# Per-tile and per-part waits at the seams of a three-stage float32 kernel, an early table load, and two moved layernorm pieces

### What does this kernel compute?

```python
x = x + cross_attention(layernorm(x), ctx, ctx, weights, bias, mask)  # 256 queries, 4096 keys per batch
x = x + self_attention(layernorm(x), Wq, Wk, Wv, Wout, bout)          # 16 heads of 16
x = x + routed_ffn(layernorm(x), Wr, br, Wup, ..., Wdown, bdown)      # 64 experts of 64, all tokens

# cross attention
attn = softmax(q @ k.T / 0.72) * mask
y = (attn @ v + bias) @ weights
# self attention, output projection
y = a @ Wout.T + bout
# routed ffn
scores = softmax(x @ Wr + br)
fs = grouped_top(scores)              # sorted per expert, groups of 64 tokens, the best groups kept
h = silu(x @ Wup + bup) * (x @ Wgate + bgate) * fs
y = h @ Wdown + fs @ bdown
```

### Which lines change?

- `turn_x`, `turn_queries` and `turn`: the transposes of a normalized pair of tiles run tile by tile, each after a wait for its own tile, where they waited for both and ran by column half.
- `project` (cross attention), `project_output` (self attention) and `router`: the two chains that read only the high part of the activations come first, the chain with their low part last, with the wait for the low part ahead of it. The first project call on the banks of the last turn keeps its wait for both.
- Turn 0 of the cross attention: `layernorm(1)` (two tiles) stands right after the inverse roots in block 5, not at the end of block 6.
- Self attention: the inverse roots for the last batch (11 small VectorE operations) go from pair 6 of step 1 to pair 2 of step 2.
- Feed-forward: after the square root ScalarE runs a one-column Silu into an unread tile, ahead of the first high part.

```diff
@@ -319,9 +319,9 @@
 
     def turn_x(self, pe, b, ps):
         SQ = self.SQ
-        pe.wait_ge(self.xn_done, self.NQ * (b + 1))
-        for c in range(self.DC):
-            for t in range(self.NQ):
+        for t in range(self.NQ):
+            pe.wait_ge(self.xn_done, self.NQ * b + t + 1)
+            for c in range(self.DC):
                 last = self.nc.tensor.transpose(ps[:, c * SQ + t * P:c * SQ + (t + 1) * P],
                                                 self.XN[:, t, c * P:(c + 1) * P], self.ident[:])
         last.then_inc(self.xturned, 1)
@@ -903,6 +903,7 @@
                             ln.variances(dve, NQ, NQ * B)
                     if first and j == B + 1:
                         ln.inverses(dve, NQ, NQ * B, 1)
+                        layernorm(1)
                     if isinstance(i, int) and i == 1 and j == 3:
                         dve.wait_ge(whi_done, 1)
                         nc.vector.tensor_tensor(w_lo[:], w_raw[:], w_hi[:].bitcast(F32), ALU.subtract).then_inc(wlo_done, 1)
@@ -912,7 +913,7 @@
                                                 ).then_inc(prep.wlo_done, 1)
                     if weighing and j == NJ - 2:
                         row_sums(i - 1)
-                    if more and j == NJ - 2:
+                    if more and not first and j == NJ - 2:
                         layernorm(i + 1)
                     if scoring and not more:
                         if j == LN_MOMENTS:
@@ -1005,13 +1006,13 @@
         @block.tensor
         def _(pe):
             def turn_queries(b):
-                pe.wait_ge(xn_done, NQ * (b + 1))
                 if isinstance(b, int) and b == 0:
                     pe.wait_ge(ident_in, 16)
 
                 wait(pe, plo_done, tiles(b - 2, NJ - 2, NQ - 1))
-                for c in range(DC):
-                    for t in range(NQ):
+                for t in range(NQ):
+                    pe.wait_ge(xn_done, NQ * b + t + 1)
+                    for c in range(DC):
                         last = nc.tensor.transpose(psX[:, c * SQ + t * P:c * SQ + (t + 1) * P], XN[:, t, c * P:(c + 1) * P], ident[:])
                 last.then_inc(xturned, 1)
 
@@ -1070,11 +1071,16 @@
                 last.then_inc(pv_done, 1)
 
             def project(b, psW=psW):
-                pe.wait_ge(otlo_done, DC * (b + 1))
+                if psW is psW_last:
+
+                    pe.wait_ge(otlo_done, DC * (b + 1))
+                pe.wait_ge(othi_done, DC * (b + 1))
                 pe.wait_ge(wlo_done, 1)
                 for t in range(NQ):
                     n = 0
-                    for a, w in ((oT_hi, w_hi), (oT_lo, w_hi), (oT_hi, w_lo)):
+                    for a, w in ((oT_hi, w_hi), (oT_hi, w_lo), (oT_lo, w_hi)):
+                        if a is oT_lo:
+                            pe.wait_ge(otlo_done, DC * (b + 1))
                         for c in range(DC):
                             last = nc.tensor.matmul(psW[t], a[:, c, t * P:(t + 1) * P], w[:, c, :],
                                                     start=(n == 0), stop=(n == 3 * DC - 1))
@@ -1460,7 +1466,7 @@
                     if i == 1 and p == 2:
                         ln.moments(dve, 3 * NQ, NT)
                         ln.variances(dve, 3 * NQ, NT)
-                    if i == 1 and p == PAIRS - 2:
+                    if i == 2 and p == 2:
                         ln.inverses_alone(dve, 3 * NQ, NT, 2)
                     if i == 1 and p == PAIRS - 1:
                         dve.wait_ge(wohi_done, 1)
@@ -1534,11 +1540,13 @@
                 last.then_inc(oturned, 1)
 
             def project_output(b):
-                pe.wait_ge(otlo_done, b + 1)
+                pe.wait_ge(othi_done, b + 1)
                 pe.wait_ge(wolo_done, 1)
                 for t in range(NQ):
                     n = 0
-                    for a, w in ((oT_hi, wo_hi), (oT_lo, wo_hi), (oT_hi, wo_lo)):
+                    for a, w in ((oT_hi, wo_hi), (oT_hi, wo_lo), (oT_lo, wo_hi)):
+                        if a is oT_lo:
+                            pe.wait_ge(otlo_done, b + 1)
                         for c in range(DC):
                             last = nc.tensor.matmul(psN[:, t * D:(t + 1) * D], a[:, c, t * P:(t + 1) * P], w[:, c, :],
                                                     start=(n == 0), stop=(n == 3 * DC - 1))
@@ -1673,6 +1681,7 @@
         br = sb("br", [E, 1])
         bup = sb("bup", [P, NC])
         bgate = sb("bgate", [P, NC])
+        unread = sb("unread", [P, 1])
         diag = sb("diag", [P, E])
         tq_of = sb("tq_of", [P, TQ // 2])
         with ExitStack() as reused:
@@ -1712,6 +1721,7 @@
         up_done = sem("up_done")
         gate_done = sem("gate_done")
         silu_done = sem("silu_done")
+        silu_table = sem("silu_table")
         logits_done = sem("logits_done")
         logits_saved = sem("logits_saved")
         logits_turned = sem("logits_turned")
@@ -1828,6 +1838,9 @@
 
 
             ffx.ln.roots(act, 1, slice(NT - ffx.NQ, NT))
+
+            act.wait_ge(ffx.ln.std_done, 1)
+            nc.scalar.activation(unread[:], ffx.ln.std[:, NT - 1:NT], ACT.Silu).then_inc(silu_table, 1)
             ffx.hi_part(act, LAST, psX)
             act.wait_ge(small_in, 96)
             act.wait_ge(logits_done, 1)
@@ -1886,11 +1899,14 @@
 
         @block.tensor
         def _(pe):
-            def router(h):
+            def router(h, batches):
 
                 cols = slice(h * BANK, (h + 1) * BANK)
                 n = 0
-                for a, b in ((wr_hi, xT_hi), (wr_hi, xT_lo), (wr_lo, xT_hi)):
+                pe.wait_ge(ffx.hi_done, batches)
+                for a, b in ((wr_hi, xT_hi), (wr_lo, xT_hi), (wr_hi, xT_lo)):
+                    if b is xT_lo:
+                        pe.wait_ge(ffx.lo_done, batches)
                     for k in range(DC):
                         last = nc.tensor.matmul(psR[0:E, cols], a[:, k, :], b[:, k, cols],
                                                 start=(n == 0), stop=(n == 3 * DC - 1))
@@ -1926,15 +1942,13 @@
                     hidden(c + 1, 1)
 
 
-            pe.wait_ge(ffx.lo_done, LAST)
             pe.wait_ge(wr_lo_done, 1)
-            router(0)
+            router(0, LAST)
             pe.wait_ge(wlo_done, 1)
             project(psU, 0, 0, 0)
             ffx.turn(pe, LAST, XN, psX)
             project(psG, 0, 1, 0)
-            pe.wait_ge(ffx.lo_done, LAST + 1)
-            router(1).then_inc(logits_done, 1)
+            router(1, LAST + 1).then_inc(logits_done, 1)
             project(psU, 0, 0, 1).then_inc(up_done, 1)
             project(psG, 0, 1, 1).then_inc(gate_done, 1)
             pe.wait_ge(logits_saved, 1)
```

### What does the profiler show before the change?

One profiled execution on the slowest core, in us unless ns is written; L12 is line 12 of the kernel. 1 busy time (PEld: TensorE's weight loads), 2 busy tenths in 40 slices (PEclk: granted clock), 3 DMA queues, 4 the chain that ended last, 5 costly groups with the idle time before them and its releaser, 6 DMA issues. The chain is left out here.

```text
span 643.8 us, 10999 instructions
## 1 busy us (share of the span) xinstructions
PE 618.5 (96%) x3738; PEld 502.5 (78%) x3738; DVE 468.2 (73%) x770; ACT 336.0 (52%) x544; POOL 262.8 (41%) x189
## 2 busy tenths in 40 slices
PE   8989999999999898999988999999999999999997
PEld 6669989998988897777755788887887776777785
DVE  5877786576696777876666598878887345888855
ACT  3477667648775773877764623332232223454552
POOL 3489859968985461100001222122221321343430
PEclk9999999999999999999999999999999999999999
DMA  8766747765753540000001211111112443676622
GB/s 263 249 224 249 265 161 258 254 242 195 249 216 127 187 164 15 24 2 2 1 3 25 66 34 49 49 49 50 33 50 68 150 142 102 211 232 218 228 60 73
DMA packets 33464, 84.31 MB, mean 131 GB/s; under 512 B 5136, under 2 KB 12880, under 8 KB 33424
## 3 DMA queue, kind: packets, MB, share of 16 engines
q1 hardware_dynamic: 33424, 83.78, 38.6%
HBM read 82.45 MB, written 1.31 MB: 130 GB/s over the span
## 5 line engine op out<-in xcount | busy, mean ns | idle before, releaser
L963 POOL TENSOR_TENSOR xa_probs<-xa_probs,xa_mask 128x512 f32<-128x512 f32 x64 | 92.6, 1469 | 38.5 <-ACT xa_probs L673 35.0
L1868 POOL TENSOR_TENSOR fx_w_lo<-fx_w_raw,fx_w_hi 128x512 fp32r<-128x512 f32 x31 | 42.8, 1382 | 141.3 <-ACT fx_w_hi L1813 141.3
L2053 DVE SCALAR_TENSOR_TENSOR ff_G<-ff_psG,ff_bgate,ff_G 128x1024 f32<-128x1024 f32 x32 | 41.1, 1283 | 47.9 <-PE ff_psG L1906 33.1
L1817 ACT ACTIVATE ff_G<-ff_psU,ff_bup 128x1024 f32 (+1 forms) x32 | 35.7, 1116 | 65.3 <-PE ff_psU L1906 65.2
L801 DVE TENSOR_TENSOR xa_pT_lo<-xa_psP,xa_pT_hi 128x512 fp32r<-128x512 f32 x64 | 41.1, 683 | 36.5 <-ACT xa_pT_hi L681 36.4
L968 POOL TENSOR_TENSOR xa_vals_lo<-xa_vals_raw,xa_vals_hi 128x1024 fp32r<-128x1024 f32 x24 | 63.1, 2631 | 5.8 <-ACT xa_vals_hi L663 5.8
L1878 POOL TENSOR_TENSOR ff_d_lo<-ff_d_raw,ff_d_hi 128x256 fp32r<-128x256 f32 x32 | 34.4, 1077 | 65.7 <-ACT ff_d_hi L1824 65.7
L681 ACT ACTIVATE xa_pT_hi<-xa_psP 128x512 fp32r<-128x512 f32 x64 | 34.7, 596 | 46.2 <-PE xa_psP L1025 46.2
L2059 DVE TENSOR_TENSOR ff_h_lo<-ff_G,ff_h_hi 128x1024 fp32r<-128x1024 f32 x32 | 41.6, 1302 | 19.3 <-ACT ff_h_hi L1827 17.4
L1813 ACT ACTIVATE fx_w_hi<-fx_w_raw 128x512 fp32r<-128x512 f32 x31 | 19.6, 632 | 54.0 <-PE ff_psG L1906 35.9
L794 DVE TENSOR_TENSOR split_lo<-xa_keysT_raw,split_hi 128x1024 fp32r<-128x1024 f32 (+1 forms) x30 | 44.6, 1494 | 4.3 <-ACT split_hi L657 2.1
(11 more groups left out here) (384 smaller groups left out, 1569.5 us busy)
## 6 DMA issues: line engine op xcount, KB each, us to landing
xa_mask<-in_mask SPq DMA_DIRECT2D x32, 512.0 KB, 4.2
xa_vals_raw<-in_ctx_ SPq DMA_DIRECT2D x32, 512.0 KB, 3.6
ff_scores<-fs_scratch SPq DMA_DIRECT2D x64, 256.0 KB, 3.3
xa_keysT_raw<-in_ctxT SPq DMA_DIRECT2D x30, 512.0 KB, 3.5
fx_w_raw<-in_up_gate SPq DMA_DIRECT2D x32, 256.0 KB, 2.6
ff_d_raw<-in_down SPq DMA_DIRECT2D x32, 128.0 KB, 2.9
X<-in_x SPq DMA_DIRECT2D x4, 256.0 KB, 7.0
xa_vals_raw<-in_ctxT SPq DMA_DIRECT2D x2, 512.0 KB, 7.6
```

What stands on the lines that cost most here:

```text
L963: nc.gpsimd.tensor_tensor(probs[:, j % 2, q, :], probs[:, j % 2, q, :], mask[:, j % 2, q, :], ALU.mult).then_inc(masked, 1)
L1868: nc.gpsimd.tensor_tensor(w_lo[:, s], w_raw[:, s], w_hi[:, s].bitcast(F32), ALU.subtract).then_inc(wlo_done, 1)
L2053: nc.vector.scalar_tensor_tensor(row(c), psG[:], bgate[:, c:c + 1], row(c), ALU.add, ALU.mult).then_inc(gated, 1)
```

### How long did it take before?

| | |
|---|---|
| time, median of 3 runs | 644.46 us (643.78 to 645.15) |
| profiled execution, its own time | 645.85 us |
| profiled execution, span | 643.8 us |
| PE busy | 618.5 us (96%) |
| VectorE (DVE) busy | 468.2 us (73%) |
| ScalarE (ACT) busy | 336.0 us (52%) |
| GpSimd (POOL) busy | 262.8 us (41%) |
| granted TensorE clock | 0.998 |

### Did it help?

About level: a run takes 0.47% less time than it did.

The changed kernel took 641.01 us (median of 10 runs, 640.02 to 644.33) where the kernel before took 644.94 us (median of 10 runs, 643.44 to 645.73). The ratio is 0.9953, 95% interval 0.9938 to 0.9969: about 3.0 us faster (2.0 to 4.0). The ratio compares the means of the ten runs (641.75 and 644.75 us); the medians lie 3.9 us apart, because three runs of the changed kernel took 643.6 to 644.3 us, at granted clocks of 0.994 to 0.997, and the other seven 640.0 to 641.6 us. The profiled execution took 641.6 us with a span of 639.5 us.

A forecast was written before the change was run, and what follows sets the result against it. PE, busy 618.5 of 643.8 us and working in order, was taken as the bound. Gains of 0.8 + 0.4 + 0.5 + 0.8 + 0.2 + 0.4 - 0.1 = 3.0 us gave 641.5 us, between 640.1 and 643.6.

The forecast's parts named there:

- the first silu: Feed-forward start: the 1.28 us table load moves to where ScalarE waits for transposes, so about 0.8 us of PE's wait goes.
- the projections: High-part matmuls run inside waits for low parts: 0.5 us gained at the last cross projection, 0.5 and 0.3 at output projections.
- the moved layernorm: Turn 0, one block up: 1.4 us or more gone, 0.7 lost at score copies; one stall loses 0.3; 0.4 gain taken.
- the moved inverse roots: Self attention: the 1.1 us wait for the maximum mostly goes, worth 0.55; about 0.65 lost in step 2; net loss 0.1.
- The transposes by tile and the second router: Feed-forward start: transposes by tile and the second router's low part behind the high ones give 0.4 us more.
- Transposes by tile: Ahead of the feed-forward: running the transposes by tile gives 0.2 us.

### Why was the prediction right, and where two of its steps missed?

The prediction was 641.5 us, 3.0 us less than before, and the kernel took 641.01 us, a ratio of 0.9953 (0.9938 to 0.9969): 3.0 us less by the means of ten runs each, 3.9 by the medians. The steps on the first silu and on the projections were right. That the sum came out so near is in part luck: the moved layernorm lost 0.64 us in the profiled execution where a gain of 0.4 was taken, the moved inverse roots won 0.60 where a loss of 0.1 was, and these errors of 1.0 and 0.7 us cancelled to 0.3.

**The main cause of the gain** is that TensorE, busy for 96% of the time and taking its work in order, no longer stands still at five seams. By the time between the same matmuls in the two traces, the start of the feed-forward gave 1.30 us, the two last output projections 0.99, the last cross projection 0.46, and the moved inverse roots 0.60 net; the transposes ahead of the feed-forward added 0.07. Against this the end of turn 0, with the moved layernorm, was 0.64 us longer in the profiled execution. Together 2.8 us.

**The first silu.** The step was that a load of ScalarE's function table of 1.28 us stood ahead of it and that about 0.8 us of TensorE's wait would go. The transposes by tile and the second router were to give 0.4 us more. Right, both: the whole stretch gave 1.30 us, and with the early one-column Silu alone (it pulls the load ahead to where ScalarE waits for the transposes), the kernel was 0.8 us faster (644.28 against 644.87 us, ratio 0.9988, interval 0.9979 to 0.9997), and this stretch 0.86 us shorter, which leaves 0.44 us for the others. The trace has the load at the same 1.28 us at both places, so it was moved and not removed. The Trainium skill, "ScalarE: Activation LUTs", "What ACT_TABLE_LOAD costs", gives about 1283 ns for every table set; the trace agrees.

**High parts first.** The step was that the first tile's four high-part matmuls fit into each wait for the low part, 0.5 us at the cross projection, 0.5 and 0.3 us at the output projections. Right in mechanism; 0.46, 0.49 and 0.50 us came. The last was put at its wait of 0.3 us, too small: the view of waits counts from the end of the matmul before, and matmuls there last 0.39 us but start 0.23 us apart when none waits, so a wait costs more than its row says. It does not matter that the last chain still waits for the low part: the cross projection's wait is still 0.68 us of 1.16, but 0.48 us of work is behind it. With this part alone in the kernel before, the same stretches were 0.48, 0.49 and 0.48 us shorter, and that of the second router, at the start of the feed-forward, 0.22; the kernel took 642.96 us (ratio 0.9962, interval 0.9948 to 0.9975).

**Transposes by tile.** 0.2 us was expected ahead of the feed-forward and 0.07 came. The wait in front of them fell from 0.81 to 0.51 us, but what follows took most of that back. In turn 0 the first tile's transposes ran 1.3 us early (with the layernorm at its old place) and gained nothing, because the split behind them needs both tiles. This part of the change was not run alone.

**The moved layernorm: the first step that missed.** The prediction took a gain of 0.4 us, between a larger gain without a stall and a loss of 0.3 with one stall. The profiled execution of the changed kernel had one stall, and the stretch was 0.64 us longer than before, twice the price: the two normalizations took 1.78 us, the second ended with a GpSimd operation that had started 0.35 us after the first, and the score copy behind them let TensorE wait 1.75 us. It is a race. In another profile with the layernorm at the same place GpSimd started 0.15 us later, counted from the same VectorE instruction, the pair took 0.74 us, and the stretch was 1.17 us shorter, which is 0.53 us less than before the change. With GpSimd's operation held until the pair was done, the pair took 0.74 us, TensorE's wait fell from 1.75 to 0.72 us and the stretch from 16.48 to 15.64 us; that shows the cause of the stall. What the move is worth on the whole is not settled. With the layernorm back in its old place the stretch was 15.89 us, as before the change (15.84), but the old place has a race of its own and took 15.29 us in one profile; and the kernel took 640.90 us, 0.1 us under the changed kernel's 641.01, with overlapping intervals. How often the stall comes in executions that were not profiled is not known. The Trainium skill, "SBUF — State Buffer", "SBUF: two separate sides", says that VectorE in a two-port mode and GpSimd take a shared pair of ports by an exclusive lock for a whole instruction, and that the other blocks. The traces agree: the stalled normalizations end with the GpSimd operation, at 3.17 us for two of them where 0.74 us is their undisturbed time.

**The moved inverse roots: the second step that missed, and the one with the wrong sign.** The prediction gave only 0.55 us for TensorE's wait of 1.1 us for the maximum, since it took the exponential that was running to be next in line, and set 0.65 us of loss at the new place against it. The loss was seen nearly rightly (0.78 us). But the stretch with the wait was 1.38 us shorter. The timeline of the changed kernel there has these rows:

```profile
272.34 1.03 ACT L1399 ACTIVATE sa_probs<-sa_psE 128x1024 f32<-128x1024 f32 x1 [0.26 <-PE sa_psE L1506]
...
275.25 0.40 PE L389 MATMUL sa_psS<-pr_kq 64*128 64x256 f32 x4
...
275.75 1.03 ACT L1399 ACTIVATE sa_probs<-sa_psE 128x1024 f32<-128x1024 f32 x1
...
276.04 1.07 PE L1523 MATMUL sa_psO<-sa_probs,sa_v 128*32 128x256 f32 x16
```

The weighing at 276.04 us reads the exponentials of the step before, the last of which ended at 273.37 us, and starts while the one of 275.75 us, of the next batch, is still running. So nothing stood behind the wait, and all of it counted. With the roots put back alone, the stretch went from 1.15 to 2.52 us and the one at the new place from 1.94 to 1.17, so the move is worth 0.60 us in the traces; the time of that kernel, 641.99 us (ratio 0.9965, interval 0.9944 to 0.9987), is too uncertain to tell. Part of the old price was again GpSimd: one small operation of 0.17 us lasted 1.14 us beside a GpSimd addition.

**What stays open.** The profiled executions differ by 4.25 us, more than the 3.0 between the means or the 3.9 between the medians. Of this, 0.88 us is at the start, where the seven profiles (the two kernels and five variants) vary from 6.54 to 7.42 us whatever was changed, and 0.96 us is in the 280 us behind the feed-forward's start, where they vary by 1.6 us; on the other side 0.45 us was lost in the last cross turn, at a place that took 9.35 us in four of the kernels and 9.80 in this one. The causes of these are not known.

### What carries over to other kernels?

On an engine that runs in order, split each wait at a seam by what it guards and put the work that needs only the early part ahead of it: the gain is the length of that work, up to the wait, even if the last piece still waits (here 0.46 to 0.50 us at each of three projections). Before a share of a wait is written off because "something else is next in line", look up which result the next instruction reads: in a pipelined stage it can be one of an earlier step. A VectorE operation on the critical path that can be blocked by GpSimd is to be placed by what GpSimd runs at that moment, not by program order alone; where 0.15 us decides, a wait that orders the two makes the outcome one. And where such a race stands, one profile of each kernel does not give the sign of a change: a stretch that nobody touched was 0.55 us shorter in one profile than in another.

### What did the runs show of the hardware?

- A 128x256 float32 `tensor_scalar` from SBUF to SBUF on VectorE did not run beside GpSimd's `tensor_tensor` in any of these profiles: two of them took 0.74 us alone, 1.78 us with one GpSimd operation in the way and 3.17 to 3.18 us with two. The score copy, a `tensor_scalar` from PSUM, kept its 0.68 us while GpSimd was running (31.28 to 31.96 us in the changed kernel, beside an operation from 31.16 us). By the Trainium skill, "SBUF — State Buffer", "Who interferes with whom", a VectorE instruction with at most one SBUF input outside the two-port modes does not contend with GpSimd; the trace agrees for this copy.
- Even an operation on 128x2 elements was held until the end of the GpSimd instruction: it took 1.14 us instead of 0.17 and, in the kernel with the inverse roots put back, ended at 272.02 us, GpSimd's at 272.00.
- VectorE's low part of keys, 128x512 from two SBUF inputs, lasted 2.26 us beside GpSimd in the changed kernel, where the same operation took 0.69 us in the kernel before when it started first (24.41 us, ahead of GpSimd's half of the keys at 24.46 us, which then lasted 1.81 us and not its usual 1.30). In these rows the one that started first kept its time and the other paid.
